# A two-layer interaction kernel: the first layer built from y tile 0 and its turned copy in place of a b tile

**Profiler page.** One profiled execution on the slowest core, in us unless ns is written; L12 is line 12 of the kernel. 1 busy time (PEld: TensorE's weight loads), 2 busy tenths in 40 slices (PEclk: granted clock), 3 DMA queues, 4 the chain that ended last, 5 costly groups with the idle time before them and its releaser, 6 DMA issues.

```text
span 2203.3 us, 24806 instructions
## 1 busy us (share of the span) xinstructions
PE 2137.9 (97%) x8428; PEld 1436.0 (65%) x8428; DVE 1888.2 (86%) x1950; ACT 1586.0 (72%) x1816; POOL 1875.6 (85%) x1052
## 2 busy tenths in 40 slices
PE   0999999999999999999999999999999999999999
PEld 0566666666666666666666666666666666666665
DVE  2889899889998899888898889988898888998882
ACT  1776777777776777767777777777777778777663
POOL 7888898898998899888898889889898887777772
PEclk9999999999999999999999999999999999999999
DMA  3667767677666776677766686677776676666662
GB/s 80 161 148 168 182 150 154 144 187 168 150 150 151 181 169 150 148 164 167 165 151 147 167 189 143 150 155 175 169 160 145 149 184 162 146 142 144 151 140 55
DMA packets 113200, 339.33 MB, mean 154 GB/s; under 512 B 22641, under 2 KB 23409, under 8 KB 110130
## 3 DMA queue, kind: packets, MB, share of 16 engines
q0 software_dynamic: 47360, 226.53, 51.4%
q1 hardware_dynamic: 65714, 111.22, 15.7%
HBM read 11.56 MB, written 0.00 MB: 5 GB/s over the span
## 4 chain that ended last, share of the span: by engine, by line
PE 95%; POOL 1%; DMA 1%; DVE 1%; issue 1%; ACT 1%; SPq 0%
PE misc L405 20%; PE acc L414 20%; PE acc L422 20%; PE acc L415 20%; PE ybank L400 5%; PE acc L480 5%; POOL emb L289 1%; PE misc L466 1%; PE misc L488 1%; PE misc L458 1%; PE ybank L380 1%; DMA xr<-xr 1%; DVE raw L643 1%; PE misc L380 0%; ACT xr L563 0%
## 5 line engine op out<-in xcount | busy, mean ns | idle before, releaser
L313 POOL TENSOR_TENSOR low<-raw,high 128x1024 fp32r<-128x1024 f32 (+1 forms) x512 | 1424.2, 2785 | 149.1 <-PE acc L422 114.9
L558 ACT CAST high<-raw 128x1024 fp32r<-128x1024 f32 (+1 forms) x512 | 565.4, 1152 | 311.9 <-DVE raw L643 307.1
L643 DVE TENSOR_TENSOR raw<-ybank,xr 128x1024 f32<-128x1024 f32 (+1 forms) x512 | 671.9, 1353 | 21.1 <-DMA xr<-xr 9.5
L414 PE MATMUL acc<-high,w2h 128*128 128x512 f32 x1152 | 516.4, 448 | 0.0
L405 PE MATMUL misc<-whole,w1t 128*128 128x512 f32 x1024 | 484.0, 595 | 0.0
L643 DVE TENSOR_TENSOR sums<-ybank,xr 128x1536 f32<-128x1536 f32 x256 | 447.4, 1748 | 9.5 <-DMA minus<-sums 8.3
L415 PE MATMUL acc<-high,w2l 128*128 128x512 f32 x1152 | 454.3, 394 | 0.0
L556 ACT ACTIVATE minus<-sums 128x1536 fp32r<-128x1536 f32 x256 | 381.4, 1490 | 3.6 <-PE acc L422 0.5
L647 DVE TENSOR_TENSOR whole<-ybank,bsb 128x512 f32<-128x512 f32 x512 | 328.7, 683 | 54.3 <-ACT bsb L576 51.4
L422 PE MATMUL acc<-low,w2h 128*128 128x512 f32 x1152 | 354.9, 416 | 0.0
L307 POOL DMA_DIRECT2D minus<-sums x256 | 281.8, 1101 | 77.7 <-PE acc L415 66.4
(11 more groups left out here) (75 smaller groups left out, 1852.5 us busy)
## 6 DMA issues: line engine op xcount, KB each, us to landing
minus<-sums POOLq DMA_DIRECT2D x256, 768.0 KB, 6.8
xr<-xr SPq DMA_DIRECT2D x128, 224.0 KB
xr<-xr SPq DMA_DIRECT2D x128, 192.0 KB
xr<-xr SPq DMA_DIRECT2D x128, 160.0 KB, 2.5
emb<-neg POOLq DMA_DIRECT2D x16, 1024.0 KB, 6.8
xr<-xr SPq DMA_DIRECT2D x128, 96.0 KB, 2.4
xr<-xr SPq DMA_DIRECT2D x128, 64.0 KB
emb<-land SPq DMA_DIRECT2D x7, 1024.0 KB, 4.6
```

The lines of the kernel that those rows point to most:

```text
L313: nc.gpsimd.tensor_tensor(rest_of(k), product_of(k), round_of(k).bitcast(F32), ALU.subtract)\
L414: nc.tensor.matmul(psum, weights[:, w, :], round_of(k)[:, i, :], start=first and i == 0, stop=False)
L558: nc.scalar.copy(round_of(k), product_of(k)).then_inc(s_round[k], 1)
L643: nc.vector.tensor_tensor(product_of(k), y, x, ALU.mult).then_inc(s_product[k], 1)
```

**Starting point.**

| what | value |
|---|---|
| time, median of 3 (2205.55 to 2206.45) | 2205.6 us |
| profiled execution: its time, its span | 2205.06 us, 2203.3 us |
| busy TensorE, VectorE, GpSimd, ScalarE | 2137.9, 1888.2, 1875.6, 1586.0 us |
| TensorE busy in the stretch 1131.2 to 2000 us (868.8 us) | 868.35 us |
| one copy of the b tile to the next, ScalarE, 1313.31 to 1329.69 | 16.38 us |
| granted TensorE clock, mean | 0.998 |

**Computes.**

```python
def _cin_layer(h, h0, W, b):
    Wr = W.reshape(W.shape[0], h.shape[1], h0.shape[1])
    x = jnp.einsum('bhd,bmd,ohm->bod', h, h0, Wr) + b[None, :, None]
    return jax.nn.relu(x)

e = stack of 32 gathered rows                  # (1024, 32, 64) f32
x1 = _cin_layer(e, e, W1, b1)                  # all pairs of fields -> 128
direct2 = _cin_layer(x1[:, :64], e, W2, b2)    # 64 x 32 pairs -> 128
z = jnp.sum(jnp.concatenate([x1[:, 64:], direct2], axis=1), axis=-1)
h = relu(concatenate([z, dense_ctx]) @ W_top1 + b_top1)
y = relu(h @ W_top2 + b_top2) @ W_top3
```

**Modification.** The b tile and its selection matmul are gone. ScalarE copies y tile 0 to `ysame`; two transfers turn it by 16 partitions into `yrot`; the first layer's four products are y tile 0 with `yrot`, and y tiles 2, 1, 3 with `ysame`. The small piece holds the squares of 32 fields, and weights and field orders are set to match. The orders of work on TensorE, GpSimd, ScalarE and VectorE change with it. Cut to its core:

```diff
+L1_WITH = (None, 2, 1, 3)
+            def turn_y(c):
+                sp.wait_ge(s_ysame, c + 1)
+                sp.dma_start(yrot[0:P - TURN, :], ysame[TURN:P, :]).then_inc(s_yrot, 16)
+                sp.dma_start(yrot[P - TURN:P, :], ysame[0:TURN, :]).then_inc(s_yrot, 16)
...
+                    rotate(c, g % 2)
+                    if live(c + 1):
+                        turn_y(c + 1)
...
 # GpSimd
+                rest_by_pool(c, Z)
...
                 rest_by_pool(c, X)
+                rest_by_pool(c, Y)
+                rest_by_dma(c, E)
                 if now and (g < MOVE_AT or later):
                     ...
-                rest_by_pool(c, Y)
-                rest_by_dma(c, E)
-                rest_by_pool(c, Z)
...
 # TensorE
-            if live(c - 2):
-                use_rest(c - 2, Z, last=True)
             if live(c - 1):
-                use_round(c - 1, X)
+                use_round(c - 1, Z)
...
             if live(c - 1):
-                use_round(c - 1, Y)
+                pe.wait_ge(s_whole, c)
+                nc.tensor.matmul(before, w2w[:, :], whole[:, YS, :], start=False, stop=False).then_inc(s_wused, 1)
                 use_rest(c - 1, A)
             if live(c + 1):
                 pe.wait_ge(s_stack, c + 2)
-                nc.tensor.matmul(misc[:, :], sel[:, YS, :], stack[:, 1 - parity, :],
-                                 start=True, stop=True).then_inc(s_bgen, 1)
                 if live(c - 1):
-                    pe.wait_ge(s_whole, c)
+                    pe.wait_ge(s_product[E], c)
                 make_y(1, 0)
             if live(c - 1):
                 use_round(c - 1, E)
                 use_round(c - 1, B)
+                dense_step()
+                use_rest(c - 1, Z)
+                use_round(c - 1, Y)
+                use_round(c - 1, X)
+                dense_step()
             if live(c):
                 ...
                 use_round(c, A, first=True)
-            if live(c - 1):
-                pe.wait_ge(s_whole, c)
-                nc.tensor.matmul(before, w2w[:, :], whole[:, YS, :], start=False, stop=False).then_inc(s_wused, 1)
-                dense_step()
-                use_round(c - 1, Z)
-                use_rest(c - 1, Y)
-                use_rest(c - 1, B)
-                dense_step()
             if live(c + 1):
                 pe.wait_ge(s_p16, c + 2)
                 nc.tensor.matmul(misc[:, :], w16[:, :], p16[:, :], start=True, stop=False)
+            if live(c - 1):
+                use_rest(c - 1, B)
...
                 make_y(1, 2)
+            if live(c - 1):
+                use_rest(c - 1, X)
+            if live(c + 1):
                 use_l1(0)
                 ...
                 make_y(1, 3)
-            if live(c - 1):
-                use_rest(c - 1, X)
...
             if live(c - 1):
                 use_rest(c - 1, E)
+                use_rest(c - 1, Y, last=True)
...
 # ScalarE
-                act.wait_ge(s_bgen, c + 2)
-                nc.scalar.copy(bsb[:, 1 - parity, :], misc[:, :]).then_inc(s_b, 1)
-            if live(c):
-                round_part(c, A)
-            if live(c + 1):
+                act.wait_ge(s_y, (c + 1) * YS + 1)
+                nc.scalar.copy(ysame[:, :], ytile(0, 1 - parity)).then_inc(s_ysame, 1)
                 act.wait_ge(s_raw16, c + 2)
                 for to in (again16, high16):
                     nc.scalar.copy(p16[to, :], raw16).then_inc(s_high16, 1)
             if live(c):
+                round_part(c, A)
                 round_part(c, B)
...
             if live(c):
+                round_part(c, X)
+                round_part(c, Y)
                 round_part(c, Z)
-                round_part(c, Y)
-                round_part(c, X)
...
 # VectorE
-            if live(c - 1):
-                ...
-                nc.vector.tensor_tensor(whole[:, YS, :], ytile(0, 1 - parity), xr[:, 1 - parity, 0, :], ALU.mult).then_inc(s_whole, 1)
...
-                dve.wait_ge(s_b, c + 2)
-                make_l1(0)
-                nc.vector.tensor_tensor(raw16, ytile(0, 1 - parity)[EXTRA_Y, :], bsb[EXTRA_B, 1 - parity, :], ALU.mult)\
-                  .then_inc(s_raw16, 1)
+                dve.wait_ge(s_ysame, c + 2)
+                nc.vector.tensor_tensor(raw16, ytile(0, 1 - parity)[0:FIELDS, :], ysame[0:FIELDS, :], ALU.mult).then_inc(s_raw16, 1)
...
-                for k in (X, Y, Z):
-                    product(c, k, parity)
-            if live(c + 1):
-                for j in range(1, YS):
-                    make_l1(j)
-            if live(c):
+                product(c, X, parity)
+            if live(c + 1):
+                make_l1(0)
+            if live(c):
+                product(c, Y, parity)
+                product(c, Z, parity)
+            if live(c + 1):
+                for n in range(1, YS):
+                    make_l1(n)
+            if live(c):
+                ...
+                nc.vector.tensor_tensor(whole[:, YS, :], ytile(0, parity), xr[:, parity, 0, :], ALU.mult).then_inc(s_whole, 1)
                 product(c, E, parity)
```

More of the change, by code:

```diff
@@ L35 @@
 TURN = 16
-Y_TURN = (((0, 7), (0, 6), (1, 5), (1, 15)), ((1, 8), (0, 12), (0, 15), (1, 3)),
[3 rows of a table removed]
-B_TURN = ((0, 6), (1, 3), (0, 15), (1, 0), (0, 12), (1, 13), (0, 0), (1, 14))
-EXTRAS = 24
-EXTRA_Y, EXTRA_B = slice(0, EXTRAS), slice(32, 32 + EXTRAS)
+Y_TURN = (((0, 10), (0, 9), (0, 2), (0, 5)), ((1, 3), (0, 11), (1, 9), (0, 6)),
[3 rows of a table added]
+L1_WITH = (None, 2, 1, 3)
 GROUP_YX = (((1, 2, 3), (0,)), ((1, 2, 3), (1,)), ((1,), (2, 3)), ((2,), (2, 3)), ((3,), (2, 3)), ((0,), (1, 2, 3)))
@@ L126, in dlrm_tower @@
         identb = sb("identb", [P, P], BF16)
-        sel = sb("sel", [PARTS * FIELDS, YS + 1, P], BF16)
+        sel = sb("sel", [PARTS * FIELDS, YS, P], BF16)
         w1t = sb("w1t", [P, YS + 1, CIN])
         w16 = sb("w16", [P, CIN], F32R)
+        second = sb("second", [FIELDS, 1])
         w2h = sb("w2h", [P, SPLITS, CIN], F32R)
@@ L135, in dlrm_tower @@
         stack = sb("stack", [PARTS * FIELDS, 2, N], BF16)
-        again16, low16, high16 = (slice(at, at + EXTRAS) for at in (32, 64, 96))
+        again16, low16, high16 = (slice(at, at + FIELDS) for at in (32, 64, 96))
         p16 = sb("p16", [P, N], F32R)
-        bsb = sb("bsb", [P, 2, N])
+        ysame = sb("ysame", [P, N])
+        yrot = sb("yrot", [P, N])
         xr = sb("xr", [P, 2, XS, N])
@@ L155, in dlrm_tower @@
         ysb = land[0:1, :, :].rearrange("p f d -> p (f d)")[:, 0:NB]
-        h1, h2 = whole, bsb
+        h1 = whole
+        h2 = land.rearrange("p f d -> p (f d)")[:, NB:NB + MT2 * N].rearrange("p (k n) -> p k n", n=N)
         def flat(tiles):
@@ L163, in dlrm_tower @@
         head_rest = [raw[:, i, :].rearrange("p (f d) -> p f d", f=FIELDS) for i in range(2)]
-        sel32 = flat(raw[0:PARTS * FIELDS, 2:4, :])[:, 0:(YS + 1) * P].rearrange("p (j n) -> p j n", n=P)
+        sel32 = flat(raw[0:PARTS * FIELDS, 2:4, :])[:, 0:YS * P].rearrange("p (j n) -> p j n", n=P)
         ybank = ctx.enter_context(nc.psum_tensor("ybank", [P, YS + 1, N], F32))
@@ L206, in dlrm_tower @@
         s_stack = sem("s_stack")
-        s_bgen = sem("s_bgen")
-        s_b = sem("s_b")
+        s_ysame = sem("s_ysame")
+        s_yrot = sem("s_yrot")
         s_y = sem("s_y")
@@ L269, in move @@
                 sp.dma_start(emb[:, :, :], land[:, :, :]).then_inc(s_emb, 16)
[L271 to L275, removed]
-                for g in range(PER_TILE):
-                    rotate(t * PER_TILE + g, g % 2)
-                    if g == MOVE_AT:
+            turn_y(0)
+            for t in range(TILES):
+                for g in range(PER_TILE):
+                    c = t * PER_TILE + g
+                    rotate(c, g % 2)
+                    if live(c + 1):
+                        turn_y(c + 1)
+                    if g == MOVE_AT and t < TILES - 1:
                         move(t + 1)
-            for g in range(PER_TILE):
-                rotate(CHUNKS - PER_TILE + g, g % 2)
             sp.wait_ge(s_act, len(MLP))
@@ L418, in use_rest @@
             def use_rest(of, k, last=False):
-                psum = here if last else before
+                psum = before
                 pe.wait_ge(s_rest[k], (of + 1) * (16 if k in BY_DMA else 1))
@@ L439, in dense_step @@
                 elif n == 1:
-                    pe.wait_ge(s_whole, CHUNKS - 1)
+                    pe.wait_ge(s_product[E], CHUNKS - 1)
                 elif n < MLP_BANKS:
@@ L498, in pe_iteration @@
                 make_y(1, 3)
-            if live(c - 1):
-                use_rest(c - 1, X)
-            if live(c + 1):
-                for j in range(1, YS):
-                    use_l1(j)
+                for n in range(1, YS):
+                    use_l1(n)
             if live(c - 1):
                 use_rest(c - 1, E)
+                use_rest(c - 1, Y, last=True)
         @block.tensor
@@ L511, in _ @@
             pe.wait_ge(s_w1, 1)
```

(74 more changed lines are left out.)

**Effect.** The edit cost 4.6% of the run time.

The kernel takes 2306.2 us (median of 4, 2297.9 to 2319.2) against 2205.9 us before: 1.046 of it, 95% interval 1.041 to 1.051. It is slower by 100 us, and its runs lie 21 us apart where those of before lie within 1 us.

A forecast was written before the change was run, and what follows sets the result against it. TensorE was taken to set the time (95% of the chain that ended last, busy 97% of the span). Sum: 2205.6 - 29 + 2 and a little for new waits, 2180 us, range 2173 to 2197.

The forecast's parts named there:

- The saving: On TensorE, the matmul that makes the b tile is removed: 0.23 us a chunk, 29 us over 128 chunks.
- The step that failed: Two added transfers per chunk, 256 KB, issued behind six turns of x, land about 1 us ahead of VectorE's need.
- The way to slower that was named: Stores sharing DMA with extra turns land over 1 us late; VectorE sets 16.6 us a chunk, 2234 us; slower: 0.12.
- The end: The last chunk's store of group E follows all four GpSimd groups, about 2 us later at the end.
- the forecast of 2180: Whole kernel: 2180 us, range 2173 to 2197, chance of faster 0.81.

**Why the prediction was wrong.**

- The saving: one 512-column matmul fewer, put at 0.23 us a chunk and 29 us in all. Right in kind and nearly in size: the usual pitch, from one chunk's first turn of x to the next one's, fell from 16.38 to 16.18 us, 25.4 us in all.
- The step that failed: that the two transfers of the turned copy, issued behind the six turns of x, land about 1 us ahead of VectorE's need. No working was given for it. It holds in an undisturbed chunk, where the turn lands 2.4 us after its issue and 1.0 us ahead, but it was taken for every chunk. In the new order GpSimd issues group E's 768 KB accumulating store less than 2 us ahead of or behind the turn in nearly every chunk. In 31 of 128 chunks the store came first; in 20 of these the turn came late, up to 6.4 us after its issue, VectorE waited up to 4.0 us, and TensorE stood. With the turn alone left out, so that the first layer makes other pairs, the kernel took 2259.7 in place of 2306.2 us.
- A step that was missing: the new GpSimd order puts the row gathers behind that store, and the move of the next tile's rows waits for the last of them. That was not priced at all. SyncE waited 48.1 us for gathers (4.5 before), and ScalarE, TensorE and the next chunk waited in turn. With the turn already left out, making the last gathers earlier took the kernel from 2259.7 to 2208.6 us.
- The way to slower that was named, group A's store landing over a microsecond late until VectorE sets the pace, was the wrong one. The store did get closer to VectorE's need (from 8.4 to 6.5 us), but it landed sooner than before (median 5.9 us and not 6.9), and VectorE waited for it 23.0 us in all, at most 1.3 us at a time. In a chunk in which it waited 0.38 us the pitch was still 16.2 us.
- The end was put 2 us longer; it was 4.0 us longer.

The main cause of the 100 us: the new order issues transfers with little slack (the turn of y, the move of the next tile's rows) beside or behind large ones on the same DMA engines, and TensorE stands when they are late. With the turn left out and the last gathers earlier, 97.6 of the 100 us are gone: 2208.6 us. The two overlap, so their shares depend on which is taken first: the turn is worth 46.5 us alone and 76 us once the gathers are early, the gathers 21 us alone and 51 us once the turn is out. Leaving the turn out also takes its bytes away, and no run prices the wait and the bytes apart. TensorE's waits for VectorE and for ScalarE's rounding grew to 86 us (54.2 and 31.9), from 3.9 and nothing. The stalls cost more than their length, as matmuls after them ran at half the clock: a mean granted clock of 0.978 over 2317.4 us is 51 us of full speed not granted, and 0.998 over 2203.3 us is 4. So up to 47 us of the loss, an estimate from these four numbers, is the clock; what of it fell into the stalls themselves cost nothing more.

With both out the kernel is level with before, and does not gain, since the 25 us saved went to other places. Chunks 10 and 12 of each tile's 16 (counted from 0), whose turns of x follow the 1 MB store of the negations, took 20 us beyond the usual pitch. Chunks 0 and 2, ahead of which VectorE makes its two reductions, took 5 us, for a reason that no run tested, and the end 4 us. With that 1 MB store cut to an eighth as well, so that the remainders of most fields are left out, the kernel took 2185.3 us, close to the forecast of 2180; but that is the new kernel with three pieces of its work changed or left out, and the new kernel as it is was never near it. Why the x turns behind that store cost 20 us in the new kernel and 4 in the old was not isolated. The new VectorE order leaves less work for it before the turn is needed: group B's product began 5.4 us after the start of x's ReLU in a chunk after (1023.92 to 1029.32), and 6.3 us in one before (1325.46 to 1331.76); that this is the reason is argued, not shown.

**What to carry to other kernels.**

Where TensorE is busy all the time, a removed matmul is worth its spacing only as long as every other wait stays inside its slack; so list the transfers with little slack (here 1.0 us), and look at which large transfer another engine may issue just ahead of each. A landing time read from undisturbed issues isn't a bound. Moving a gather or a store on one engine's queue moves everything that waits for it an engine further on: follow its semaphore to the end.

**What was not expected of the hardware.**

A turn of 224 and 32 KB took 2.3 to 3.0 us to land where it was issued ahead of a 768 KB accumulating store on another queue. Issued 0.4 to 1.8 us behind it, it came late in 20 chunks, 2.9 to 6.4 us after its issue. Runs of one kernel then scatter: 21 us with the race of turn and store, 4 us with the store put behind the gathers and so mostly behind the turn, 3 us with the turn left out. And each of the 17 stalls of TensorE of 2.4 to 6.1 us after the first 100 us was met by a stretch at half the clock (matmuls 0.42 us apart, not 0.23), so that the mean granted clock fell from 0.998 to 0.978. Of the ten stalls of 0.7 to 2.2 us one was, near the end.
